# Moving small operations, loads and setup work in a two-layer image kernel on one core

### Which function is being tuned?

```python
# layer 0
f_norm = x / jnp.linalg.norm(x, axis=1, keepdims=True)
d_norm = negative_dict / jnp.linalg.norm(negative_dict, axis=1, keepdims=True)
sim = jnp.einsum('bchw,nc->bnhw', f_norm, d_norm)
dist = (1.0 - sim) * 0.5
apm = jnp.min(dist, axis=1, keepdims=True)
index = jnp.argmin(dist, axis=1)
replace_map = (apm < THRESHOLD).astype(x.dtype)
restructured = jnp.transpose(negative_dict[index], (0, 3, 1, 2))
out = x * (1.0 - replace_map) + restructured * replace_map
...
# layer 1
out = lax.conv_general_dilated(binarize(x), binarize(w_dw), ..., feature_group_count=C)   # 3x3
out = batchnorm(out, g1, b1, m1, v1)
out = lax.conv_general_dilated(binarize(out), binarize(w_pw), ...)                        # 1x1
out = batchnorm(out, g2, b2, m2, v2)
...
x = x + _L0_conv_ref(_gn(x), ...)
x = x + _L1_conv_ref(_gn(x), ...)
```

### Which lines change?

The constants are split over four semaphores, and the small ones are issued by ScalarE's queue. The diagonal matrices are built on ScalarE by 36 scaled copies. Image 1 is loaded straight into `X` and measured there, 12 chunks ahead of the first step and 20 in steps 0 to 16, and is not streamed. For all images the measuring ends at step 16 of the image before in place of 20. On VectorE, rounding (`round_lower`) comes ahead of `finish` in a step; the operations from `root_inverse` to `norm_scaled`, which were spread over steps 25 and 26, are all put at the end of step 23, just ahead of `choose`. The group variance uses the other depthwise PSUM tile. On GpSimd, `add_bias` is put off by two or three steps (but for the last image), and some packs go ahead of the square sums.

```diff
...
 TOTAL = STEPS * (NI + 1)
-LAST_STAT = 20
-MEANS_FREE = 7
+LAST_STAT = 16
+MEANS_UNIT = 4
+EARLY_STATS = 12
 BLOCKS = NB * NI
...
 
+def bias_step(q, i):
+
+    step = unit_step(q, i)
+    return step + (0 if q == NI - 1 else 2 if q == NI - 2 or step % NT == 0 else 3)
+
+
 def by_step(entries):
...
 UNITS = by_step((unit_step(q, i), (q, i)) for q in range(NI) for i in range(CS))
+BIASES = by_step((bias_step(q, i), (q, i)) for q in range(NI) for i in range(CS))
 PRODUCTS = by_step((product_step(q, u, m), (q, u, m)) for q in range(NI) for u in range(NU)
...
     if p == 1:
-        return n * (LAST_STAT + 1) // (NB * KC)
+        return (n - EARLY_STATS) * (LAST_STAT + 1) // (NB * KC - EARLY_STATS)
     return STEPS * (p - 1) + LAST_STAT + 1 - NB * KC + n
...
 
-STATS = by_step((stat_step(p, n), (p, n)) for p in range(1, NI) for n in range(NB * KC))
+STATS = by_step((stat_step(p, n), (p, n)) for p in range(1, NI) for n in range(NB * KC)
+                if p > 1 or n >= EARLY_STATS)
 
...
                if p * CS * 2 + n >= 2 * CS + 2:
+                if p > 2 or n > 1:
                     sp.wait_ge(stat_bn, p * NB * KC + n - 1)
...
 
-            sp.dma_start(dict_rows, dic.rearrange("(k n) c -> n k c", n=P)).then_inc(const_in, 16)
-            sp.dma_start(pw_raw, w_pwT.rearrange("(k c) n -> c k n", c=P)).then_inc(const_in, 16)
-            sp.dma_start(wd[:], w_dw.rearrange("(k c) o i j -> c k (o i j)", c=P)).then_inc(const_in, 16)
-            for i, v in enumerate(bn):
-                sp.dma_start(bnv[:, i, :], v).then_inc(const_in, 16)
+            sp.dma_start(dict_rows, dic.rearrange("(k n) c -> n k c", n=P)).then_inc(dict_in, 16)
+            sp.dma_start(pw_raw, w_pwT.rearrange("(k c) n -> c k n", c=P)).then_inc(pw_in, 16)
             for b in ORDER:
...
                     load(0, b, i)
-
             sp.dma_start(table[1:ND + 1, :], dic).then_inc(table_in, 16)
-            sp.wait_ge(zero_ok, 1)
-            sp.dma_start(table[0:1, :], zero_row).then_inc(table_in, 16)
-            stream(1, 0)
-            stream(1, 1)
-            sp.wait_ge(dve_setup, 5)
-            for n, b in enumerate(ORDER):
-                sp.wait_ge(stat_bn, KC * (n + 1))
+            sp.wait_ge(act_setup, KC + 2)
+            for b in ORDER:
                 for i in range(PARTS[b]):
+                    sp.wait_ge(loaded[b][i], 16)
                     load(1, b, i)
...
                 for p, n in STATS.get(step + 1, []):
-                    if p > 1 or n > 1:
+                    if p > 1:
                         stream(p, n)
...
                 at_least(pool, back_ok, KC * (g - 1))
+                if g == 0:
+                    pool.wait_ge(table_in, 16)
                 for t in range(NT):
...
 
-            pool.wait_ge(table_in, 32)
+            pool.wait_ge(zero_in, 16)
             pool.wait_ge(pe_setup, 4)
...
                     gather(g - 1)
+                if t == 1:
+                    for q, i in UNITS.get(step + 1, []):
+                        if i:
+                            pack(q, i)
                 if 0 < g < BLOCKS and t == 1:
...
                     low(g + 1, t)
-                for q, i in UNITS.get(step + 1, []):
-                    if i:
-                        pack(q, i)
-                for q, i in UNITS.get(step, []):
+                if t != 1:
+                    for q, i in UNITS.get(step + 1, []):
+                        if i:
+                            pack(q, i)
+                for q, i in BIASES.get(step, []):
                     add_bias(q, i)
...
 
-            act.wait_ge(const_in, 16 * 11)
+            act.dma_start(wd[:], w_dw.rearrange("(k c) o i j -> c k (o i j)", c=P)).then_inc(small_in, 16)
+            for i, value in enumerate(bn):
+                act.dma_start(bnv[:, i, :], value).then_inc(small_in, 16)
+            act.wait_ge(zero_ok, 1)
+            act.dma_start(table[0:1, :], zero_row).then_inc(zero_in, 16)
+            act.wait_ge(dict_in, 16)
             for k in range(KC):
...
                              accum_out=d_n2[:, k:k + 1]).then_inc(act_setup, 1)
+            act.wait_ge(small_in, 16 * 9)
             a.activation(wds[:], wd[:], ACT.Sign).then_inc(act_setup, 1)
+            act.wait_ge(pw_in, 16)
             a.activation(pw[:], pw_raw, ACT.Sign, saturate=False).then_inc(act_setup, 1)
...
 
+            act.wait_ge(pool_setup, 4)
+            for k in range(KC):
+                for tap in range(9):
+                    a.activation(diag[:, k, tap], ident16[:], ACT.Copy,
+                                 scale=wds[:, k, tap:tap + 1], saturate=False).then_inc(diag_ok, 1)
+
             def root_of_variance(p):
...
 
-            act.wait_ge(pool_setup, 4)
             act.wait_ge(dve_setup, 3)
...
             act.wait_ge(stat, STAT_STEPS)
-            act.wait_ge(table_in, 32)
+            act.wait_ge(zero_in, 16)
             for k in range(KC):
...
                         signs(q, i)
-                if p + 1 < NI and s == LAST_STAT + 4:
+                if p + 1 < NI and s == LAST_STAT + 5:
                     root_of_variance(p + 1)
...
 
-            dve.wait_ge(const_in, 16 * 11)
+            dve.wait_ge(small_in, 16 * 9)
             eps_in = bnv[:, 3:8:4, :]
...
 
-            def diagonals():
-                dve.wait_ge(pool_setup, 4)
-                dve.wait_ge(act_setup, KC + 1)
-                for k in range(KC):
-                    for tap in range(9):
-                        last = v.tensor_scalar(diag[:, k, tap], ident16[:], wds[:, k, tap:tap + 1], None,
-                                               ALU.mult, saturate=False)
-                last.then_inc(diag_ok, 1)
-
-
             def chunk_stats(p, n):
...
                     dve.wait_ge(stat, (p - 1) * STAT_STEPS + 1)
-                if p:
-                    dve.wait_ge(streamed[n % 2], 16 * ((p - 1) * NB * KC // 2 + n // 2 + 1))
+                if p > 1:
+                    dve.wait_ge(streamed[n % 2], 16 * ((p - 2) * NB * KC // 2 + n // 2 + 1))
                     x_n = x_next[:, n % 2]
                 else:
-                    dve.wait_ge(loaded[b][k * PARTS[b] // KC], 16)
-                    x_n = X[:, 0, k, px(b)]
+                    dve.wait_ge(loaded[b][k * PARTS[b] // KC], 16 * (p + 1))
+                    x_n = X[:, p, k, px(b)]
                 v.bn_stats(bn6[:, k, b, :], x_n).then_inc(stat_bn, 1)
...
                 dve.wait_ge(stat_mm, 2 * p + 2)
-                v.tensor_scalar(var[:], dwp[0][:, KC:2 * KC], GN_EPS, None, ALU.add).then_inc(stat, 1)
+                v.tensor_scalar(var[:], dwp[1][:, 0:KC], GN_EPS, None, ALU.add).then_inc(stat, 1)
 
...
             norm_scaled(0)
-            diagonals()
+            for n in range(EARLY_STATS):
+                chunk_stats(1, n)
             for step in range(TOTAL):
...
                     group_spread(p + 1)
-                if after == 4:
-                    group_variance(p + 1)
                 if after == 5:
-                    root_inverse(p + 1)
-                if after == 6:
-                    norm_scale(p + 1)
-                for q, u, m in PRODUCTS.get(step - 1, []):
-                    finish(q, u, m)
+                    group_variance(p + 1)
                 for q, i in UNITS.get(step - 1, []):
                     round_lower(q, i)
-                if after == 3:
-                    group_square(p + 1)
-                if after == 5:
-                    root_quotient(p + 1)
-                if after == 6:
-                    norm_shift(p + 1)
+                for q, u, m in PRODUCTS.get(step - 1, []):
+                    finish(q, u, m)
                 if g < BLOCKS:
...
                     stream_mean(p - 1)
-                if after == 5:
-                    root_refined(p + 1)
                 if returned(step):
                     keep(*returned(step))
-                if after == 3:
-                    group_second(p + 1)
-                if after == 6:
-                    norm_scaled(p + 1)
                 if g < BLOCKS:
...
                     residual(*returned(step))
-                if after == 5:
+                if after == 3:
+                    group_square(p + 1)
+                    group_second(p + 1)
+                if after == 7:
+                    root_inverse(p + 1)
+                    root_quotient(p + 1)
+                    root_refined(p + 1)
                     root_halved(p + 1)
+                    norm_scale(p + 1)
+                    norm_shift(p + 1)
+                    norm_scaled(p + 1)
                 if g < BLOCKS and t == NT - 1:
...
                 pe.wait_ge(stat, p * STAT_STEPS + 1)
-                at_least(pe, mid_ok, 2 * ((p - 2) * CS + MEANS_FREE))
+                at_least(pe, mid_ok, 2 * ((p - 2) * CS + MEANS_UNIT + 1))
                 t_.matmul(dwp[0][:, 0:KC], group_mean[:], mv[:, :, 0], start=True,
...
                 pe.wait_ge(stat, p * STAT_STEPS + 3)
```

(34 more changed lines are left out.)

### Where does the old version spend its time?

How to read it: one execution, slowest core, us unless ns; L and a number is a source line. 1 busy time by engine, 2 the same in 40 slices (tenths; PEclk the granted TensorE clock), 3 DMA queues, 4 the chain that set the end, 5 groups by cost and what they waited for, 6 DMA issues and landing times.

```text
span 2858.6 us, 44265 instructions
## 1 busy us (share of the span) xinstructions
PE 2671.5 (93%) x13695; PEld 1384.6 (48%) x13936; DVE 2438.8 (85%) x5355; ACT 2186.4 (76%) x3234; POOL 2186.9 (77%) x2189
## 2 busy tenths in 40 slices
PE   1888999999999999999999999999999999999987
PEld 0444455454545545454554545455454554555542
DVE  7897988889898888989888898888989888887754
ACT  3568787787877878788787878778787787877853
POOL 2668878787878878787787877878777887878852
PEclk9899999999999999999999999999999999999999
DMA  7433556555556565565565655655655655644333
GB/s 287 159 126 115 180 195 204 194 192 207 199 184 212 192 207 201 183 222 185 190 219 181 222 188 196 212 185 194 205 198 176 214 193 204 206 137 170 109 118 118
DMA packets 249275, 534.58 MB, mean 187 GB/s; under 512 B 22721, under 2 KB 22721, under 8 KB 249026
## 3 DMA queue, kind: packets, MB, share of 16 engines
q1 hardware_dynamic: 208082, 397.50, 39.1%
q0 software_dynamic: 40960, 134.25, 15.7%
HBM read 397.45 MB, written 135.27 MB: 186 GB/s over the span
## 4 chain that ended last, share of the span: by engine, by line
PE 67%; DVE 18%; issue 5%; POOL 4%; DMA 4%; ACT 2%; SPq 0%; DVEq 0%; POOLq 0%; ACTq 0%
PE dwp L928 13%; PE pwp L945 13%; PE sim L886 11%; PE sim L888 11%; PE sim L887 11%; PE back L910 6%; DMA x_next<-in_x 3%; DVE bn L636 2%; DVE quot L673 2%; DVE back L731 2%; DVE X L739 2%; DVE X L755 2%; DVE tops L704 2%; PE misc L872 1%; POOL rows L421 1%
## 5 line engine op out<-in xcount | busy, mean ns | idle before, releaser
L421 POOL DMA_INDIRECT rows<-table,row_at x512 | 492.4, 962 | 415.3 <-DVE row_at L723 288.6
L886 PE MATMUL sim<-dT_hi,g_hi 128*128 128x512 f16 x2048 | 780.6, 381 | 18.8 <-DVE top_at L709 10.8
L887 PE MATMUL sim<-dT_lo,g_hi 128*128 128x512 f16 x2048 | 780.0, 381 | 0.0
L888 PE MATMUL sim<-dT_hi,g_lo 128*128 128x512 f16 x2048 | 779.7, 381 | 0.0
L493 ACT ACTIVATE sq_ring<-X,aff_q 128x512 f32<-128x512 f32 x512 | 411.8, 805 | 466.5 <-POOL sq_sum L383 466.5
L390 POOL TENSOR_TENSOR g_lo<-g_ring,g_hi 128x512 f16<-128x512 f32 x512 | 593.2, 1159 | 118.3 <-ACT g_hi L486 115.3
L928 PE MATMUL dwp<-plane,diag 128*128 128x512 bf16 x2304 | 547.4, 382 | 17.5 <-POOL plane L413 10.8
L704 DVE MAX8 tops<-sim 128x8 f32<-128x512 f32 x512 | 356.6, 696 | 214.7 <-PE sim L888 212.9
L945 PE MATMUL pwp<-mid,pw 128*128 128x512 fp8e4 x2048 | 483.7, 379 | 14.8 <-DVE lower L746 2.6
L500 ACT ACTIVATE g_sel<-X,aff 128x512 f32<-128x512 f32 x512 | 411.3, 803 | 46.3 <-DVE back L731 46.3
L486 ACT ACTIVATE g_hi<-X,aff_g 128x512 f16<-128x512 f32 x512 | 410.0, 801 | 10.0 <-PE sim L888 10.0
(11 more groups left out here) (93 smaller groups left out, 2969.1 us busy)
## 6 DMA issues: line engine op xcount, KB each, us to landing
x_next<-in_x SPq DMA_DIRECT2D x480, 256.0 KB, 5.6
X<-in_x SPq DMA_DIRECT2D x96, 1024.0 KB, 6.8
out<-X SPq DMA_DIRECT2D x96, 1024.0 KB, 6.1
X<-in_x SPq DMA_DIRECT2D x64, 512.0 KB, 5.8
out<-X SPq DMA_DIRECT2D x64, 512.0 KB, 3.2
rows<-table,row_at POOLq DMA_INDIRECT x512, 5.6
rows<-in_L_conv_negative_dict SPq DMA_DIRECT2D x1, 1024.0 KB, 6.0
X<-in_L_conv_w_pw SPq DMA_DIRECT2D x1, 1024.0 KB, 7.7
```

Source lines behind the costliest of these rows:

```text
L421: pool.indirect_dma_start(rows[:, g % 2, t, :], None, table[:, :], bass.IndirectOffsetOnAxis(row_at[:, g % 2, t:t + 1], 0)).then_inc(gathe ...
L886: t_.matmul(sim[t % 2][:], g_h, dT_hi[:, k], start=(k == 0), stop=False)
L887: t_.matmul(sim[t % 2][:], g_h, dT_lo[:, k], start=False, stop=False)
L888: last = t_.matmul(sim[t % 2][:], g_l, dT_hi[:, k], start=False, stop=(k == KC - 1))
```

### What were the times without the change?

| what | value |
|---|---|
| time, median of 3 | 2854.07 us (2849.81 to 2857.67) |
| profiled execution: its time, its span | 2860.53 us, 2858.6 us |
| busy PE, DVE, ACT, POOL | 93%, 85%, 76%, 77% of the span |
| chain that ended last | PE 67%, DVE 18%, issue 5%, POOL 4%, DMA 4%, ACT 2% |
| PE busy in 40:80, 80:120, 300:460, 2780:2860 us | 18.32, 33.75, 155.28, 56.12 us |
| granted TensorE clock, mean | 0.993 of full speed |

### What happened to the run time?

The edit saved 3.8% of the run time.

The kernel after takes 2746.18 us (median of four, 2744.77 to 2747.18), that before 2852.91 us beside it: a ratio of 0.9622, 95% interval 0.9606 to 0.9637, so 107 us less. The profiled execution of after spans 2744.2 us; that of before lay 7.6 us above its median, so differences between the two traces add up to 114.4 us, not 107. (In the diff above, the line `if p * CS * 2 + n >= 2 * CS + 2:` is one that the change takes out.)

The account below looks back on a forecast made before the run. TensorE was taken to bound the long middle part, busy about 97% of each window, so gains come only where it waits. Start, middle and tail: 2854 - 27 - 42 - 14 = 2771, say 2772 us, range 2748 to 2802.

Parts of the forecast that it names:

- the start: Start and image 0: diagonals moved to ScalarE -10, constants split -4, shorter TensorE waits in image 0 -13; together -27 us.
- the middle: Middle images: quot, moved to where GpSimd waits for row_at, becomes short; 42 of 49 us of TensorE's waits go.
- the tail: Image 15: rounding first runs beside the pointwise products, so TensorE's 14.3 + 6.7 us of waits shrink; -14 us.
- quot waits until GpSimd's unbroken run ends: VectorE: quot lasts 4.0 us in the mean because it ends just as GpSimd's unbroken run ends.
- two rows of waits: TensorE's waits following quot, 29.5 + 19.1 us, recurring about once an image; 42 of these 49 us taken as gain.
- a latency that would remain: Tail: some latency remains after rounding goes first, so 14 us is taken from waits of 14.3 + 6.7 us.
- The diagonals: Start: 36 operations, 20.4 us on VectorE, fit in ScalarE's idle time; TensorE's wait behind the first search is 10.8 us; -10.
- The 4 us for splitting the constants: Start: splitting the constants lets ScalarE begin before 11.4 us; -4 us.
- a term for the waits, 13 us: Image 0: VectorE waits for x_next and once behind quot; half of TensorE's 26 us of waits, 80 to 240 us; -13.
- The strongest way to be slower: Rounding first delays finishes of the other 240 units by 0.67 us each, 2933 us; given little, slower overall 0.02.

### Why the direction was right and the size too small

The forecast was 2772 us, range 2748 to 2802, with three gains: 27 us at the start (up to the end of image 0's layer 0), 42 in the middle (the 14 images behind it), 14 in the tail (layer 1 of the last image). The time is 2746.2, 107 us below before and 1.8 us under the range; the two traces, from which the sizes below come, differ by 114 us. All three places paid; all three terms were too small, the middle's by most. That the start came near its 27 us was in part luck: 4 us of it did not come, and a gain that had no term made up for them.

**The main cause is the small scale operations on VectorE that waited for GpSimd.** With these alone put back where they were spread, the kernel took 2785.5 us, 39 over after; with GpSimd's order put back as well, 2810.2, 64 over, 0.6 of the 107 us. One of them, quot, a product of four elements a partition, lasted 4.0 us in the mean before, 0.17 after. That it waits for GpSimd, and not for its data, was shown by an extra operation on constants in the same place: with two inputs from SBUF, or as a tensor_scalar, it lasted 0.7 to 1.0 us in the mean with a pack first in GpSimd's step and about 4.4 us with the packs last; as a reciprocal 0.17 us either way. The Trainium skill (SBUF — State Buffer, Who interferes with whom) says that VectorE and GpSimd share a port pair under an exclusive lock, that an operation with two SBUF inputs contends with GpSimd's reads, and that a tensor_scalar can take the pair in a two-port mode; the three forms that waited agree (744, 1031 and 951 ns). The same page (SBUF: two separate sides) has the lock held for the whole instruction. By that a wait would be about one GpSimd operation, an estimate of 1.1 to 1.3 us from their durations here; the 3.99 us measured is the rest of one and three whole ones back to back, so here the wait went on past three boundaries.

The forecast said that quot waits until GpSimd's unbroken run ends. That reading was not exact: quot ended as GpSimd took up a pack's small COPY, and the run went on behind it.

**The middle was put at 42 us and is 61.5 in the traces.** The step that failed is the size of TensorE's waits. The forecast took 42 us of two rows of waits from 300 to 2700 us before, 29.5 us in 25 waits and 19.1 us in 14. A third row of the same view was left out, and so were waits ahead of 300 us. The row left out, and TensorE's wait for the sign planes that GpSimd packs, in image 1 before (228.3 to 400 us):

```profile
PE misc L872 <- DVE back L731: 5.0, 15, 0.7
...
PE dwp L928 <- POOL plane L413: 5.9, 4, 2.6
```

The same wait in image 1 of after (196 to 360.6 us):

```profile
PE dwp L938 <- POOL plane L417: 1.9, 1, 1.9
```

Besides, listed idle time is too short: a matmul is shown 0.38 us long while the next starts 0.22 us after it, so each listed wait lacks 0.16 us. The three waits of the image from 740 to 910 us before, the last column being the idle time listed:

```profile
838.33 0.38 PE L888 MATMUL sim<-dT_hi,g_lo 128*128 128x512 f16 x1
840.39 0.66 PE L910 MATMUL back<-ident,rows 128*128 128x128 f32 x4 [1.69 <-DVE X L739]
...
843.93 0.38 PE L888 MATMUL sim<-dT_hi,g_lo 128*128 128x512 f16 x1
844.63 0.63 PE L872 MATMUL misc<-ident,sq_sum 128*128 128x128 f32 x4 [0.32 <-DVE back L731]
...
846.17 0.38 PE L888 MATMUL sim<-dT_hi,g_lo 128*128 128x512 f16 x1
848.14 0.38 PE L899 MATMUL misc<-ident,kept 128*128 128x128 bf16 x4 [1.58 <-DVE n L699]
```

Counted from start to start these are 1.84, 0.48 and 1.75, 4.1 us in all, against 3.6 listed; 14 images of 4.1 make 57, near the 57.3 us that putting both the operations and GpSimd's order back cost in the middle. The Trainium skill (Perfetto Trace Analysis, Tensor Engine Instruction) says that the profiler estimates a matmul's end; the trace agrees. The sum nearly closes: the three rows are 53.6 us listed in 54 waits, 62 us from start to start; after, 4.8 us in 8 waits are left, 6 us from start to start; in image 1 the wait for planes fell by 4 us, and a wait for GpSimd's g_lo rose by 2 (from 0.4 to 2.3 us). That is 58 of the 61.5 us.

GpSimd's own reordering was given no price. With it undone and the small operations left in their new place, images whose extra operation was short took 166.9 us; after took 166.0 us in the same images and 165.5 in the mean. That makes an estimate of 12 to 19 us in the middle.

**The tail was put at 14 us and is 20.4.** With rounding put back behind the finishes the kernel took 2766.6 us, and the middle did not move. The step that failed is the allowance for a latency that would remain, 7 us of the 21.0 us of waits for rounding that the forecast read. With a row that it did not count, TensorE waited 23.6 us for rounding before; 3.1 us remain. That row (2740 to 2860 us before):

```profile
PE pwp L945 <- DVE lower L746: 2.6, 3, 1.7
```

**The start was put at 27 us and is 32.3 in the traces, made up otherwise.** The diagonals were sized by TensorE's wait, 10.8 us. With them back on VectorE the kernel took 2764.9 us, 18.7 more, and TensorE waited 18.0 us for the first search: in the new order the twelve early measurements (7.2 us) stand ahead of that search too, and 10.8 + 7.2 is 18.0. They are free only in the place that the diagonals leave. The 4 us for splitting the constants did not come: the small loads from ScalarE's queue landed at 13.6 us instead of 11.4, and image 0's scale was ready at 48.2 us instead of 48.4. ScalarE's first square did start 3.2 us earlier, at 8.13 us, and then stood 2.95 us for those loads. Image 0 itself gained some 20 us: no wait for the stream, no quot (5.2 us there), and a clock that stayed up. The forecast had a term for the waits, 13 us, and none for the clock. Windows of before, the second from the end of TensorE's wait for the first search to the matmul that averages image 0's stream after layer 0 (PE busy, PEld, DVE, ACT, POOL, granted clock, DMA share, GB/s):

```profile
48.00:70.00 22.00, 7.35 (x24) 2.26 (x24) 21.93 (x42) 18.16 (x25) 16.21 (x13) 0.82 0.41 152
70.20:228.30 158.10, 134.66 (x660) 68.74 (x661) 139.16 (x323) 98.70 (x137) 105.54 (x97) 0.92 0.44 142
```

and of after, the second from the first search to the same matmul:

```profile
40.00:100.00 60.00, 45.53 (x216) 21.65 (x216) 51.47 (x120) 42.64 (x60) 41.99 (x38) 1.00 0.43 145
57.50:196.00 138.50, 125.26 (x671) 64.68 (x670) 130.46 (x318) 107.72 (x152) 115.47 (x105) 1.00 0.35 109
```

Before, TensorE stood for 2 to 11 us several times in image 0 and ran part of it at the lower level, 1.2 GHz (a mean of 0.82 and 0.92); after, the mean is 1.00 in both windows. From the first search to that matmul TensorE's busy time fell from 134.7 to 125.3 us on much the same matmuls, and its idle time from 23.4 to 13.2 us: by this reading the clock gave about 9 us and the shorter waits about 10. How the waits divide between the stream and quot was not tried apart.

The strongest way to be slower, finishes delayed by rounding first (2933 us), did not happen: with the rounding behind them the middle's intervals were the same, 165.6 and 165.5 us. The losses of the runs that undid the three terms, one at a time, add up to 64.0 + 20.4 + 18.7 = 103 of the 107 us.

### What carries over to other kernels?

An operation on a few elements is not cheap by its size: look at its mean time in every place where it stands, and when a four-element operation shows microseconds, look at what GpSimd runs beside it. Put such operations where GpSimd waits for VectorE anyway, or use a form that did not wait here: the reciprocal did not, while a tensor_scalar, which also has one tensor input, did. And when waits of TensorE are the price, add up every row of them over the whole stretch, and size each from start to start of its matmuls, not from the idle time listed.

### What did the runs show of the hardware?

- A tensor_tensor, a scalar_tensor_tensor and a tensor_scalar on 128x4 in fp32 wait alike for GpSimd: each about 4.4 us in one place with the packs last, 0.7 to 1.0 us in the mean with a pack earlier. In either order they ended 0.07 to 0.10 us after GpSimd took up a pack's small COPY; with the packs last they had passed at least three boundaries between operations by then, with a pack earlier the COPY came within 1.3 us. It is not the COPY alone that lets them in: with the operations spread and the packs earlier, the operation behind quot in the chain (std) got in as GpSimd took up a square sum (0.69 to 0.71 us, five times). What makes GpSimd let them in at one boundary and not at another stays open.
- VectorE had room for such a wait up to a size: about 1 us an image cost nothing (2745.5 us, one run), 4.4 us cost about 2.
- The same 36 diagonals, 128x128 from bf16 to fp8, cost 20.4 us on VectorE and 10.6 us on ScalarE.
